# Four counting passes instead of five in a threshold search, with another measure and a wider first bracket

## The edit

The search makes four counts instead of five, so a tile leaves the pipeline one slot earlier and one row buffer less is held. Where n is the count, the update interpolates in (n-60.5)/(n+60.5) instead of 2n-121, with a reciprocal and a product more. The first bracket reaches 1.0 deviations to each side with end values of 1.1 instead of 0.4 with end values of 80, and an end that stays has its value multiplied by 0.85 instead of 0.7. The window in which a threshold is left alone is the same.

```diff
-PASSES = 5
+PASSES = 4
 ROWS_HELD = PASSES + 1
-START_Z, BRACKET_Z = 1.712, 0.4
-START_COUNT = 40.0
-KEEP = 0.7
+START_Z, BRACKET_Z = 1.712, 1.0
+START_END = 1.1
+KEEP = 0.85
...
+        over = spare[:, 408:408 + 2 * T].rearrange("p (k n) -> p k n", k=2)
...
-            return [(s - k + 1, k) for k in (4, 3, 2, 1, 5) if 0 <= s - k + 1 < T]
+            return [(s - k + 1, k) for k in (*range(PASSES - 1, 0, -1), PASSES) if 0 <= s - k + 1 < T]
...
-                nc.vector.memset(ends[:, 0, 1, :], 2.0 * START_COUNT)
-                nc.vector.memset(ends[:, 1, 1, :], -2.0 * START_COUNT)
+                nc.vector.memset(ends[:, 0, 1, :], START_END)
+                nc.vector.memset(ends[:, 1, 1, :], -START_END)
...
-                link(nc.vector.tensor_scalar(cur[:, 1, at], signs[:, at], -1.0, float(S - 121), ALU.mult, ALU.add))
-                nc.vector.tensor_tensor(masks[:, 0, at], cur[:, 1, at], cur[:, 1, at], ALU.mult)
-                nc.vector.tensor_scalar(masks[:, 1, at], cur[:, 1, at], 0.0, None, ALU.is_ge)
-                nc.vector.tensor_scalar(masks[:, 2, at], cur[:, 1, at], 0.0, None, ALU.is_lt)
-                link(nc.vector.tensor_scalar(ends[:, :, 1, at], ends[:, :, 1, at], KEEP, None, ALU.mult))
+                nc.vector.tensor_scalar(ends[:, :, 1, at], ends[:, :, 1, at], KEEP, None, ALU.mult)
+                nc.vector.tensor_scalar(over[:, 0, at], signs[:, at], -1.0, float(S - 121), ALU.mult, ALU.add)
+                link(nc.vector.tensor_scalar(over[:, 1, at], signs[:, at], -1.0, float(S + 121), ALU.mult, ALU.add))
+                nc.vector.tensor_tensor(masks[:, 0, at], over[:, 0, at], over[:, 0, at], ALU.mult)
+                nc.vector.tensor_scalar(masks[:, 1, at], over[:, 0, at], 0.0, None, ALU.is_ge)
+                nc.vector.tensor_scalar(masks[:, 2, at], over[:, 0, at], 0.0, None, ALU.is_lt)
+                link(nc.vector.reciprocal(over[:, 1, at], over[:, 1, at]))
+                link(nc.vector.tensor_tensor(cur[:, 1, at], over[:, 0, at], over[:, 1, at], ALU.mult))
```

More of the change, by code:

```diff
@@ L79 @@
         "square_psum": 1, "vec_step": 12, "centred": 2, "var_ready": 1, "normed": 3, "length_ready": 1},
-    "attn2": {"deviation": 1, "row_copied": 12, "counted": 60, "probs_ready": 12, "pt_by_act": 12, "moments_psum": 2,
-        "scores_ready": 12, "unsure_summed": 12, "pt_psum": 12, "strips_ready": 12, "ctx_ready": 12, "vec_step": 222,
-        "var_ready": 1, "thresholds_ready": 16, "unsure_ready": 12, "sparse_ready": 12, "pt_by_vec": 7,
+    "attn2": {"deviation": 1, "row_copied": 12, "counted": 48, "probs_ready": 12, "pt_by_act": 12, "moments_psum": 2,
+        "scores_ready": 12, "unsure_summed": 12, "pt_psum": 12, "strips_ready": 12, "ctx_ready": 12, "vec_step": 228,
+        "var_ready": 1, "thresholds_ready": 15, "unsure_ready": 12, "sparse_ready": 12, "pt_by_vec": 8,
         "strips_copied": 12, "ctx_copied": 12},
```

## The program it belongs to

```python
def _L2_attn_ref(x, W, b):
    value = jnp.einsum('bnd,ed->bne', x, W) + b
    norm = jnp.linalg.norm(x, axis=-1, keepdims=True)
    normed_x = x / jnp.maximum(norm, EPS)
    cos_sim = jnp.einsum('bnd,bmd->bnm', normed_x, normed_x)
    topk_vals, topk_inds = jax.lax.top_k(cos_sim, TOP_K)      # TOP_K = 64, of 1536
    attn_sparse = jnp.zeros_like(cos_sim).at[b_idx, n_idx, topk_inds].set(topk_vals)
    attn = jax.nn.softmax(attn_sparse, axis=-1)
    return jnp.einsum('bnm,bmd->bnd', attn, value)
```

## The kernel as it stood

| what | value |
|---|---|
| time, median of 3 runs | 4829.01 us (4823.28 to 4839.16) |
| profiled execution: own time, span | 4826.62 us, 4824.8 us |
| busy, share of the span: PE, DVE, ACT | 82%, 59%, 50% |
| mean granted TensorE clock | 0.886 of full speed |
| first rows copied in the stage, batches 1, 2 | 635.7 us, 1726.76 us |
| counts (L921), each 128x1536 | 240, about 1.56 us each |
| exact search, MAX8 (L1047) | 16, so two tiles of 48, between 1805 and 3025 us |

### One profiled run, no edit

How to read it: one execution, slowest core, us unless ns; L and a number is a source line. 1 busy time by engine, 2 the same in 40 slices (tenths; PEclk the granted TensorE clock), 3 DMA queues, 4 the chain that set the end, 5 groups by cost and what they waited for, 6 DMA issues and landing times. The chain is left out here.

```text
span 4824.8 us, 73144 instructions
## 1 busy us (share of the span) xinstructions
PE 3934.2 (82%) x28088; PEld 2824.8 (59%) x28088; DVE 2837.7 (59%) x6154; ACT 2435.9 (50%) x4174; POOL 191.4 (4%) x464
## 2 busy tenths in 40 slices
PE   7887866989887964899897875798888886798888
PEld 6674644667564743577565644376656554476656
DVE  5556656666545658466645738566645747566645
ACT  4454676455332665455342657355442559355442
POOL 0000000000100000000100000000100000000100
PEclk9998977999888976999988987899888887899988
DMA  3000000000000000000000000000000000000000
GB/s 99 7 0 0 2 18 1 1 1 1 1 1 4 1 18 1 1 1 1 1 1 4 1 18 1 0 1 1 1 1 4 1 1 1 1 1 1 1 1 4
DMA packets 28793, 25.24 MB, mean 5 GB/s; under 512 B 10630, under 2 KB 27014, under 8 KB 28042
## 3 DMA queue, kind: packets, MB, share of 16 engines
q1 hardware_dynamic: 28442, 20.60, 1.6%
HBM read 19.02 MB, written 1.57 MB: 4 GB/s over the span
## 5 line engine op out<-in xcount | busy, mean ns | idle before, releaser
L750 ACT ACTIVATE big<-ps,negmax 128x1024 f32<-128x1024 f32 (+1 forms) x672 | 599.7, 899 | 217.5 <-DVE negmax L783 217.5
L736 ACT COPY big<-ps 128x512 f32<-128x512 f32 x672 | 393.7, 586 | 439.0 <-PE ps L677 435.7
L783 DVE TENSOR_REDUCE negmax<-ps 128x1 f32<-128x1536 f32 x336 | 589.9, 1758 | 38.0 <-PE ps L649 20.0
L677 PE MATMUL ps<-cst,big 128*128 128x128 f32 x4032 | 507.1, 276 | 27.7 <-ACT big L750 27.2
L677 PEld LDWEIGHTS ps<-cst,big 128*128 128x128 f32 x4032 | 448.6, 142 | 44.5 <-ACT big L750 36.2
L454 PE MATMUL ps<-cst 128*128 128x512 f32 x592 | 312.2, 685 | 89.8 <-issue 40.3
L1271 DVE TENSOR_REDUCE row_max<-ps 128x1 f32<-128x512 f32 (+3 forms) x384 | 220.7, 590 | 183.7 <-PE ps L1125 91.4
L693 PE MATMUL ps<-big,v 128*32 128x128 f32 (+1 forms) x8064 | 321.9, 277 | 8.1 <-DVE ctxt L1291 6.0
L693 PEld LDWEIGHTS ps<-big,v 128*32 128x32 f32 (+1 forms) x8064 | 233.6, 113 | 63.2 <-ACT big L736 53.8
L454 PEld LDWEIGHTS ps<-cst 128*128 128x128 f32 x592 | 126.9, 222 | 239.7 <-issue 200.3
L1639 ACT ACTIVATE big<-ps 85x512 f32<-85x512 f32 x192 | 113.5, 593 | 302.3 <-PE ps L1916 302.2
(11 more groups left out here) (437 smaller groups left out, 7748.9 us busy)
## 6 DMA issues: line engine op xcount, KB each, us to landing
rw<-in_w_route SPq DMA_DIRECT2D x128, 64.5 KB, 1.8
cst<-in_consts SPq DMA_DIRECT2D x1, 1994.0 KB, 16.3
cst<-in_consts SPq DMA_DIRECT2D x2, 768.0 KB, 22.9
out_dram<-res SPq DMA_DIRECT2D x4, 384.0 KB, 2.8
experts_in<-in_consts SPq DMA_DIRECT2D x1, 1360.0 KB, 28.1
qup<-in_patches SPq DMA_DIRECT2D x4, 260.0 KB
hall<-in_pe_low SPq DMA_DIRECT2D x2, 384.0 KB, 10.1
hall<-in_pe_up SPq DMA_DIRECT2D x2, 384.0 KB, 11.4
```

Source lines behind the costliest of these rows:

```text
L677: ins = nc.tensor.transpose(turned_bank(kind, u, g)[:, i * P:(i + 1) * P], prob[:, slot_of(kind, u), (4 * g + i) * P:(4 * g + i + 1) * P], ...
L736: copy(pt[:, slot_of(kind, u), g, 0:n], turned_bank(kind, u, g)[:, 0:n]).then_inc(*ph.mark(copier(kind, g)))
L750: nc.scalar.activation(prob[:, slot_of(kind, u), cols], src[:, cols], ACT.Exp, bias=bias, accum_out=part_sum[:, u, k:k + 1]).then_inc(*ph. ...
L783: nc.vector.tensor_reduce(negmax[:, u:u + 1], flat[:, 0:n], AX.X, ALU.max, negate=True)\
```

## Forecast, written ahead of the run

The prediction took the steady slot's bound to move from ScalarE to VectorE; 9.3 - 1.0 - 2.8 = 5.5 us per stage, 22 over four batches, gave 4807 us, 8 times in 10 between 4745 and 4870.

## Timing with the edit

The edit saved 1.2% of the run time.

The changed kernel takes 4765.48 us (median of 4 runs, 4764.74 to 4771.22) against 4826.15 us before (4 runs, 4821.10 to 4839.16). The ratio is 0.9877, 95% interval 0.9862 to 0.9893: 61 us, or 1.2%, faster. The profiled execution has a span of 4762.9 us at a mean granted TensorE clock of 0.892, against 4824.8 us at 0.886.

A forecast was written before the change was run, and what follows sets the result against it.

The forecast's parts named there:

- The bound that moves: Steady slots: one count less brings ScalarE to 10.1 us, but VectorE needs 11.8, so the slot does not shrink.
- The longer update: VectorE's bracket update: the added reciprocal and product, each behind the one before at 0.20 us, cost 0.4 us more.
- The slot of the ramp: Start of each stage: one slot goes, 9.3 us, as every tile is ready a slot earlier; three updates lose 0.4 each.
- The slots behind it: After the ramp: eight steady slots lose about 1 us together, four slots at the stage's end 0.4 us each.
- I take two again as likeliest: Exact search for rows outside the window: still runs for two tiles of 48, each holding ScalarE for 30.8 us.
- pipeline term: All four sparse-layer stages: a net gain of 5.5 us per stage, 22 us over four batches.

## Afterwards

### Why the prediction was right in direction and a third of the size

The changed kernel is 61 us faster, for two causes of about equal weight, both shown by leaving the exact search out of both kernels. With it left out, the four stages of the sparse layer took 668.34 us before and 636.88 after, so the pipeline is 31 us shorter, 7 to 8 in each stage (159.2 us instead of 167.1). And one of the two exact searches before is gone, 31 us more: leaving both out of the kernel before shortened its stages by 61.8. The prediction said 22 us, 4807 us, from the pipeline alone, with as many exact searches as before; 4765 lies inside its range of 4745 to 4870 because that range reached down to no exact search at all.

**The bound that moves.** In each slot the pipeline advances by one tile. The prediction said that one count less would free ScalarE but not shorten the steady slot, as VectorE is close behind. That is what happened: the slots before, from exponential to exponential in batch 1, took 11.69 us (five from 691.78 to 750.23) with ScalarE full, those after 11.63 us (six from 684.28 to 754.05) with ScalarE waiting 1.2 to 1.6 us for VectorE at the end of each. Four passes with the shorter old update, on which VectorE spends less, had slots of 11.3 us; that VectorE sets them is shown. In the stage of batch 1 ScalarE's busy time fell by 18 us, 139.87 to 121.56, and its length by 7.5.

**The longer update.** The reciprocal and the product that the new measure adds to VectorE's bracket update were predicted at 0.4 us. The update took 2.23 us with the old measure (735.55 to 737.78, in the run of the kernel before with four passes and nothing else changed) and 2.57 with the new (707.70 to 710.27), so 0.34. Only what waits for its forerunner costs the full 0.20 us (reciprocal 708.26, product 708.46); the first two instructions of the update, with no wait between them, start 0.08 us apart. The Trainium skill ("VectorE: DVE Perf Modes", section "Rules for kernel authors") advises to minimise the count of chained operations and not the semaphores between them. For the count this trace agrees, as each operation more costs 0.07 to 0.20 us; for the waits it differs on operands of 128x3, where an instruction behind a wait starts 0.20 us after its forerunner and one without a wait 0.08.

**The slot of the ramp.** The ramp is the part of a stage before its first exponential. One slot of it was predicted to go, 9.3 us a stage, less 1.2 for three longer updates. From the first row copy to the first exponential batch 1 took 44.38 us before and 35.07 after: 9.31 net. Only two updates of the ramp still stand in ScalarE's way, 0.33 us longer each (waits of 1.00 and 1.02 us became 1.33 and 1.36), and a third wait, of 1.03, is gone. The last slot of the ramp also has a count less, but gives that back: the first exponential, which had no wait before, now waits 1.70 us for VectorE. This term was mis-sized by 1.2.

**The slots behind it.** Predicted were 1.0 us lost in eight steady slots and 1.6 in the four at the end, 2.6 together. From the first exponential to the last, batch 1 took 122.52 us before and 124.30 after, 1.8 lost. The sum is near, but its parts are not, and partly cancel: the first six slots gained 0.9 us (70.13 to 69.23), and the last five lost 2.7 (52.39 to 55.07). Part of that loss is a term that the prediction did not have. The number of passes also decides how many turned tiles VectorE helps to copy in a stage, and four passes make it eight instead of seven:

```profile
L1009 DVE COPY big<-ps x28: 691/691/693, 684.6 to 4080.8; 128x512 f32<-128x512 f32 x28
```

```profile
L1013 DVE COPY big<-ps x32: 691/691/693, 678.0 to 4030.9; 128x512 f32<-128x512 f32 x32
```

The eighth slot, on which the added copy falls, took 11.80 us in the changed kernel and 11.05 in the same kernel with five passes. With the ramp that makes 7.5 instead of 5.5 for each stage, and 30 instead of 22 in all.

**The step that failed: "I take two again as likeliest".** This is the number of tiles that the exact search still runs for. One was left. The trace of the kernel before shows that two had run and what each costs (30.8 us predicted, 31 measured), but not how far the rows are from the window, so the number after was a guess; it was worth 31 us, more than the 22 of the whole pipeline term. The direction of the doubt was sound: the lost pass alone, with the old measure and bracket, leaves fourteen searches and takes 5169.83 us, 331 us more than the kernel before on that chip. What pays for the pass is the aim of the search. With four passes the wide bracket with the old measure leaves six searches, the ratio measure (n-60.5)/(n+60.5) with the narrow bracket twelve, both together one; with five passes and both also one. So the spared search is due to measure and bracket together, with the factor that goes with them: on five passes they spare it too, and the four stages then took 710.47 us against 730.11. The gain of the pipeline is due to the pass, which needs them; taking it away from there gave the other 42.1 us of the stages. Whether the measure or the bracket alone would spare the search with five passes wasn't run.

**What stays open.** The search that is left is the fourth tile of batch 2 in every kernel with an exact search that was run, with four or five passes, either measure and either bracket. Two equal values at the border would do that, since no threshold parts them; this wasn't looked at. The other of the two, the eleventh tile of batch 3, ran in both kernels with the old measure and the narrow bracket and in none of the others. Why the width matters so much was not tried either. By the formula, an end value near the measure of the point itself shortens the first step: with a count of 80 the measure is 0.139, the end values are multiplied by 0.85, and the step is 1.0 x 0.139 / (0.139 + 0.935) = 0.129 deviations with the wide bracket, 0.4 x 0.139 / (0.139 + 0.374) = 0.108 with the narrow one. That is an argument and no measurement.

### What to carry to other kernels

Where a search has a costly way out for the rows that it misses, the passes and the aim of the search are one quantity: count how often the way out runs, price one run from the trace (31 us here, as much as the whole pipeline gained), and forecast that number before the slots. Taking work from the engine that sets a slot gives the distance to the next engine and no more, and VectorE was 0.3 us behind; a pass fewer pays in the ramp, once for each stage. Where the runs of one kernel scatter by 30 us, compare the stage that changed, from mark to mark in the trace, and not the whole.

### What the runs showed of the hardware

- The same code between the stages took 912.96 us in one profiled execution and 931.84 in another, of different kernels; TensorE was busy for 795.71 us of it at a granted clock of 0.92 of full speed, and for 810.61 us at 0.91. The executions of one kernel scattered by 28 to 44 us in the runs without exact search and the runs of before beside them, while the stages without exact search agreed within 0.5 us in each profiled execution of the kernel before, the changed kernel and the two without exact search.
- VectorE stood 0.85 to 1.25 us idle, and 1.54 at the first tile of batch 1, between the flag that decides on the exact search and the first instruction behind the branch, in the slots of the kernel before and the changed one in which no exact search ran. After the change this lies in the slot that bounds the stage; that it could be spared wasn't tried.
- A MAX8 over 1536 values took 1.76 us and a MATCH_REPLACE8 1.74; eight rounds of both, from 1788.08 to 1817.94 us in the changed kernel, make 29.9 of the 31 us.
